# Feed-forward of a vision tower: the exponentials, the first dispatch job, the sums and the job counts are moved

### Which function is being tuned?

```python
def ffn(x, phi, w1, b1, w2, b2):          # x: (64, 49, 192)
    logits = jnp.einsum('bnd,esd->bnes', x, phi)
    dispatch = jax.nn.softmax(logits, axis=1)                       # over the tokens
    combine = softmax(logits.reshape(B, N, E * S), axis=-1)         # over all 1024 slots
    slots = jnp.einsum('bnd,bnes->besd', x, dispatch)
    h = jax.nn.gelu(jnp.einsum('besd,edh->besh', slots, w1) + b1)
    y = jnp.einsum('besh,ehd->besd', h, w2) + b2
    return jnp.einsum('besd,bnes->bnd', y, combine)
h = layernorm(h + ffn(h))
```

### What was edited?

The two exponentials become two events, that of the transposed logits (`expt`) first, and move from the end of stage 4 (before the GELU of stage 5) to stage 5 behind the rounded copy `w`. The sum over the transposed exponentials (`dt`) moves from 5.95 to 6.15, and the dispatch job of expert 0 from stage 6 to stage 7. The sums of the combine weights come in three parts, and the output and its norm half a stage later. The jobs `y` write columns 384 to 511 of the bank of `z` and no longer take part in the turns of the two banks. `free` and `ready` count exactly, over the border of the pair as well.

```diff
 JOBS = ("y", "l", "t", "w", "cd", "zt")
+IN_TURN = ("l", "t", "w", "cd", "zt")
...
-        (("t", 0), 3.55), (("t", 1), 4.65), (("exp",), 4.95), (("dt",), 5.95))]
+        (("t", 0), 3.55), (("t", 1), 4.65), (("expt",), 5.25), (("expc",), 5.26), (("dt",), 6.15))]
...
-    items += [(("cd", e), 2 * e - 1.4) for e in range(EXPERTS)]
-    return items + [(("sum",), 7.95), (("out",), STAGES + 1.35), (("norm",), STAGES + 2.5)]
+    items += [(("cd", e), 2 * e - (1.4 if e else 0.85)) for e in range(EXPERTS)]
+    return items + [(("sum", 0), 6.97), (("sum", 1), 7.97), (("sum", 2), STAGES + 0.95),
+                    (("out",), STAGES + 1.97), (("norm",), STAGES + 2.97)]
...
-    def bank(self, n):
-        return (self.first + n) % ROTATING
+    def bank(self, r, ev):
+
+        return (self.turn + turns_of(self.pairs).index((r, ev))) % ROTATING
+
+    def free(self, r, ev):
+
+        turns = turns_of(self.pairs)
+        n = turns.index((r, ev))
+        if n >= ROTATING:
+            return self.job(self.jobs[turns[n - ROTATING]] + 1)
+        before = list(self.before)
+        if not before:
+            return None
+        earlier = [i for i, x in enumerate(before) if x[1][0] in IN_TURN][n - ROTATING]
+        return self.job(earlier + 1 - len(before))
 
     def ready(self, r, *items):
 
-        return self.job(max([self.jobs[r, i] + 1 for i in items if (r, i) in self.jobs], default=0))
+
+        done = [self.jobs[r, i] + 1 for i in items if (r, i) in self.jobs]
+        done += [self.before[r + 1, i] + 1 - len(self.before) for i in items
+                 if (r, i) not in self.jobs and (r + 1, i) in self.before]
+        return self.job(max(done)) if done else None
...
+        def bank(g, r, ev):
+            return ps[:, MB + g.bank(r, ev), :] if ev[0] in IN_TURN else ps[:, ZB, HH:512]
...
                     if kind in JOBS:
-                        n = g.jobs[r, ev]
-                        b = ps[:, MB + g.bank(n), :]
-                        wait(pe, m_cp, g.job(n - ROTATING + 1))
+                        b = bank(g, r, ev)
+                        if kind in IN_TURN:
+                            wait(pe, m_cp, g.free(r, ev))
...
                     if kind == "z":
                         wait(pe, h_act, g.times(r, 2 * STAGES, 2 * i + 2))
                         wait(pe, z_cp, g.times(r, STAGES, i))
+                        if i < 2:
+                            wait(pe, m_cp, g.ready(r + 1, ("y", i)))
...
                         wait(pe, yp, g.times(r, 1, 1))
+                        if i:
+                            wait(pe, m_cp, g.ready(r, ("y", 0)))
...
-                    if kind == "exp":
+                    if kind == "expc":
                         wait(act, negmax, g.times(r, 1, 1))
                         wait(act, olink, g.times(r - 2, OLINKS, CS_READ))
                         act.activation(C[:, s, :], LS[:, :], ACT.Exp, bias=mx[:, 1:2]).then_inc(c_ex, 1)
+                    if kind == "expt":
                         wait(act, lt_sub, g.times(r, 2, 2))
                         act.activation(LT[:, :, :, :], LT[:, :, :, :], ACT.Exp).then_inc(lt_ex, 1)
...
-                    if kind == "sum":
+                    if kind == "sum" and i == 0:
                         wait(dve, c_ex, g.times(r, 1, 1))
                         ostep(1, dve.tensor_reduce(CS[:, s, :], C[:, s, :].rearrange("p (e n) -> p e n", e=EXPERTS), AX_X, ALU.add))
+                    if kind == "sum" and i == 1:
                         ostep(2, dve.tensor_reduce(ss[:, 0:1], CS[:, s, :], AX_X, ALU.add))
                         ostep(3, dve.reciprocal(ss[:, 1:2], ss[:, 0:1]))
                         ostep(4, dve.tensor_scalar(acc[:, :], B2[:, 0, :], CS[:, s, 0:1], None, ALU.mult))
-                        for e in range(1, EXPERTS):
+                    if kind == "sum" and i:
+                        for e in ((1,), (2, 3))[i - 1]:
```

More of the change, by code:

```diff
@@ L1043, in pair_items @@
                   (("w2", s), s + 2.3), (("zt", s), s + 1.4)]
-    items += [(("cd", e), 2 * e - 1.4) for e in range(EXPERTS)]
-    return items + [(("sum",), 7.95), (("out",), STAGES + 1.35), (("norm",), STAGES + 2.5)]
-ORDER = ("h", "z", "ze", "w", "w2", "out", "zt", "y", "l", "cd", "t", "exp", "dt", "sum", "norm")
+    items += [(("cd", e), 2 * e - (1.4 if e else 0.85)) for e in range(EXPERTS)]
+    return items + [(("sum", 0), 6.97), (("sum", 1), 7.97), (("sum", 2), STAGES + 0.95),
+                    (("out",), STAGES + 1.97), (("norm",), STAGES + 2.97)]
+ORDER = ("h", "z", "ze", "w", "w2", "out", "zt", "y", "l", "cd", "t", "expt", "expc", "dt", "sum", "norm")
 def ffn_stage(pairs):
@@ L1070, with turns_of @@
 STAGE_JOBS = len(jobs_of((-1, 0, 1)))
-assert STAGE_JOBS % ROTATING == 0
+def turns_of(pairs):
+    return [x for x in jobs_of(pairs) if x[1][0] in IN_TURN]
+TURNS_BEFORE_0 = len(turns_of((1,)))
+TURNS_BEFORE_1 = TURNS_BEFORE_0 + len(turns_of((0, 1)))
+assert len(turns_of((-1, 0, 1))) % ROTATING == 0
 class Stage:
@@ L1078, in __init__ @@
         self.j, self.parity = j, parity
-        self.events, self.jobs = ffn_stage(pairs), jobs_of(pairs)
+        self.pairs, self.events, self.jobs = pairs, ffn_stage(pairs), jobs_of(pairs)
         self.fixed = isinstance(j, int) and j < 1
+        self.before = jobs_of(((1,) if j == 0 else ()) if self.fixed else (-1, 0, 1))
         if self.fixed:
             self.first = JOBS_BEFORE_0 if j == 0 else 0
+            self.turn = TURNS_BEFORE_0 if j == 0 else 0
         else:
-            self.first = JOBS_BEFORE_1 - (JOBS_BEFORE_0 if pairs == (-1,) else 0)
+            last = pairs == (-1,)
+            self.first = JOBS_BEFORE_1 - (JOBS_BEFORE_0 if last else 0)
+            self.turn = TURNS_BEFORE_1 - (TURNS_BEFORE_0 if last else 0)
     def times(self, r, per, more):
```

### Where does the old version spend its time?

How to read it: one execution, slowest core, us unless ns; L and a number is a source line. 1 busy time by engine, 2 the same in 40 slices (tenths; PEclk the granted TensorE clock), 3 DMA queues, 4 the chain that set the end, 5 groups by cost and what they waited for, 6 DMA issues and landing times.

```text
span 2764.4 us, 49646 instructions
## 1 busy us (share of the span) xinstructions
PE 2457.7 (89%) x18518; PEld 1598.8 (58%) x18518; DVE 1289.6 (47%) x2922; ACT 1144.3 (41%) x1722; POOL 132.3 (5%) x236
## 2 busy tenths in 40 slices
PE   3999899999989874189999999999999999999998
PEld 1554535445353443167666666666766667666676
DVE  5333242333323235445555555555555555555554
ACT  0445344443535220244544444444444444544443
POOL 3000000000000000200000000000000000000000
PEclk9999999999999885589999999999999999999999
DMA  4435353443605000400000000000000000000000
GB/s 26 52 52 81 46 81 35 70 61 47 89 12 90 0 0 0 101 1 3 1 1 2 1 2 1 1 2 1 2 1 2 2 1 2 1 2 1 1 2 3
DMA packets 70722, 61.03 MB, mean 22 GB/s; under 512 B 42737, under 2 KB 50450, under 8 KB 70623
## 3 DMA queue, kind: packets, MB, share of 16 engines
q1 hardware_dynamic: 59800, 59.32, 14.5%
q10 hardware_dynamic: 10825, 0.31, 0.7%
HBM read 18.58 MB, written 2.41 MB: 8 GB/s over the span
## 4 chain that ended last, share of the span: by engine, by line
PE 48%; ACT 6%; DVE 2%; issue 2%; SPq 0%; DMA 0%; ACTq 0%; POOL 0%; DVEq 0%; POOLq 0%
PE psf L1321 12%; PE psf L1313 10%; PE psf L1352 9%; PE psf L1335 8%; PE psf L1344 3%; PE psf L1327 3%; ACT HF L1407 2%; PE psf L1358 2%; ACT L1400 1%; ACT L1407 1%; PE psf L1361 1%; DVE ZT L1503 1%; ACT C L1400 1%; ACT LT L1402 1%; PE psf L1349 0%
## 5 line engine op out<-in xcount | busy, mean ns | idle before, releaser
L1407 ACT ACTIVATE HF<-psf 128x768 f32<-128x768 f32 x512 | 387.4, 808 | 260.4 <-PE psf L1313 259.8
L1321 PE MATMUL psf<-HF,CT 128*64 128x384 f32 x2048 | 386.9, 499 | 0.0
L1313 PE MATMUL psf<-R,FD 64*128 64x384 f32 x3072 | 340.6, 353 | 44.1 <-DVE ZT L1503 22.6
L1313 PEld LDWEIGHTS psf<-R,FD 64*128 64x128 f32 x3072 | 257.9, 185 | 90.2 <-issue 56.7
L1352 PEld LDWEIGHTS psf<-FW,YT 128*128 128x128 f32 (+1 forms) x1280 | 211.3, 189 | 153.6 <-issue 151.7
L1352 PE MATMUL psf<-FW,YT 128*128 128x384 f32 (+1 forms) x1280 | 293.1, 358 | 1.7 <-DVE LT L1489 1.7
L1335 PE MATMUL psf<-FW,ZT 128*128 128x192 f32 x1536 | 291.9, 325 | 0.7 <-DVE ZT L1503 0.7
L1464 DVE TENSOR_TENSOR R<-psf,R 128x384 fp32r<-128x384 f32 x256 | 142.8, 558 | 292.6 <-ACT R L1394 292.6
L1335 PEld LDWEIGHTS psf<-FW,ZT 128*128 128x128 f32 x1536 | 259.0, 189 | 2.7 <-issue 1.8
L1394 ACT ACTIVATE R<-psf 128x384 fp32r<-128x384 f32 x256 | 125.7, 491 | 325.8 <-PE psf L1352 325.8
L1500 DVE COPY ZS<-psf 128x384 f32<-128x384 f32 x256 | 142.6, 557 | 229.4 <-PE psf L1321 218.6
(11 more groups left out here) (245 smaller groups left out, 2911.1 us busy)
## 6 DMA issues: line engine op xcount, KB each, us to landing
GQ<-G SPq DMA_DIRECT2D x196, 192.0 KB, 5.0
X<-in_x SPq DMA_DIRECT2D x42, 224.0 KB, 5.8
out_tokens<-fo SPq DMA_DIRECT2D x64, 36.8 KB
FW<-in_fw SPq DMA_DIRECT2D x1, 2304.0 KB, 16.1
X<-in_x SPq DMA_DIRECT2D x72, 14.0 KB, 5.7
C<-in_fw SPq DMA_DIRECT2D x2, 384.0 KB
HF<-in_fw SPq DMA_DIRECT2D x4, 192.0 KB
PH<-in_phi SPq DMA_DIRECT2D x1, 512.0 KB, 4.9
```

The source lines that it names most:

```text
L1313: ins = mm(ps[:, HB + 2 * c + img, 0:HH], D[IMG[img], e % 2, pd, P * c:P * c + P], R[IMG[img], e % 2, pr, cols], start=(n == 0), stop=(n = ...
L1321: ins = mm(ps[IMG[img], ZB, 0:HH], CT[:, i // 2 % 2, c, IMG[img]], HF[:, 2 * (i % 2) + c, img, :], start=(c == 0), stop=(c == 1))
L1407: act.activation(HF[:, 2 * (i % 2) + c, :, :], ps[:, HB + 2 * c:HB + 2 * c + 2, 0:HH], ACT.Gelu_apprx_tanh).then_inc(h_act, 1)
```

### How long did it take before?

| what | value |
|---|---|
| time, median of 3 | 2764.34 us |
| profiled execution: own time, span | 2766.21 us, 2764.4 us |
| TensorE matmul busy | 2457.7 us (89%) |
| VectorE busy | 1289.6 us (47%) |
| ScalarE busy | 1144.3 us (41%) |
| GpSimd busy | 132.3 us (5%) |
| mean granted clock of TensorE | 0.955 |
| eight stages of one pair, 1501.51 to 1550.69 us | 49.18 us |

### What did the forecast say?

TensorE was taken to bound the feed-forward. Savings of 0.73 + 0.59 + 0.45 = 1.77 us a pair, times about 31, make 55 us; less some 7 us for new small waits, the forecast was 2716 us, range 2704 to 2736.

### Faster or slower?

The edit saved 2.8% of the run time.

The changed kernel takes 2688.83 us, the median of 4 runs (2683.53 to 2689.66), against 2764.94 us before (median of 4): 76 us less. The ratio is 0.9722, with a 95% interval of 0.9705 to 0.9739. The profiled execution took 2689.66 us, its span is 2687.9 us.

What follows compares the result with a forecast made beforehand.

Steps and rivals of the forecast that it cites:

- the three places: Feed-forward, each pair: TensorE waits at stage 0's HF matmul (0.73 us), the DT transposes (0.59) and stage 6's matmul (0.64).
- The exact counts: Matmul of HF opening stage 0: exact counts remove its unneeded wait for the last ZT copy, 0.73 us a pair.
- The transposes of YP in their own columns: DT transposes behind the first YP transpose: their wait for a bank goes, 0.59 us a pair.
- The exponentials and the first dispatch job: Matmul of stage 6 waiting for the GELU: 0.45 us a pair saved, a wait of about 0.2 stays.
- "only" to move: Dispatch transposes of expert 0: they only move by one stage; no time was counted for this.
- the deduction of 7 us: Some 7 us taken off the total gain for new small waits of the reordered VectorE and ScalarE work.
- The parts of the sum lie in VectorE's idle time.: Parts of the sum on VectorE: they lie in its idle time; no time was counted for them.
- The way to a slower kernel: First transposes and sums before the ZS copy hold TensorE up 2.5 us a pair, about 2787 us; chance of slower 0.04.

### Why was the prediction right in kind and too small?

The forecast was 2716 us with a range of 2704 to 2736; the kernel took 2688.8. The direction and the three places were right, and the size was too small: 48 us forecast, 76 measured. The forecast summed idle time of TensorE, 1.77 us a pair, and TensorE's idle time in a pair did fall by 1.77 (2.14 to 0.37) in one pair and by 1.68 in the next. But the pair became 2.33 us shorter: what such waits cost beyond their idle rows, and what a moved job costs in its new place, was missing.

**The main cause.** TensorE bounds the feed-forward and stood still at three places in every pair of images; the change removes two of these waits and shortens the third. With all three put back, and everything else of the change kept, the kernel took 2762.0 us against 2763.4 for the kernel before in the same comparison, a ratio of 0.9997 (0.9988 to 1.0007). The mean pair took 49.14 us with them back, 49.14 in the kernel before and 46.80 in the changed one. Put back one at a time they cost 25.5, 30.4 and 18.3 us of feed-forward time, 74.2 together; all at once they cost 74.8.

**The exact counts.** The first matmul of HF in a pair waited for a ZT copy that it does not need. The forecast took 0.73 us a pair, the idle time in the row of the first matmul of a pair. The step from the transposes ahead of it measured 1.22 us before and 0.42 after, 0.80. With the old counts alone put back the kernel took 2712.3 us. This term was nearly right.

**The transposes of YP in their own columns.** This is the step that failed most. While the transposes of YP took one of the two banks in turn, the DT transposes behind them had to wait for the other; the forecast took 0.59 us a pair, the idle time of the DT transposes. With only this put back the kernel took 2715.5 us and the stages took 0.92 us a pair more. The step from the transpose of YP to that of DT grew by 0.76 us, since the row's idle time starts only where the modelled end of a lone transpose (0.32 us) lies, while the next one can follow 0.21 us behind its start. Another 0.11 us was a wait of the transpose of YP for the bank that the copy of R was still reading, a fourth place at which TensorE stood still; the view of waits named it only in the first pair, where it took 0.91 us. The other 0.05 is the sum of small changes in the next two stages.

**The exponentials and the first dispatch job.** The forecast counted when the GELU behind the moved exponentials would let the next matmul go, and came to 0.45 us a pair and a remaining wait of about 0.2. This counting held: the table load began 4.39 us into the stage (4.35 forecast), the matmul followed it by 6.07 us (6.07), and the wait that remained was 0.25. The step with the wait shrank by 0.39. With the exponentials and the dispatch job put back together the kernel took 2704.0 us. But the dispatch job was said "only" to move, and its move was worth 0.20 us more: it lengthens its stage by 0.61 us behind the transposes of ZS and by 0.41 behind the matmuls of HF with CT. The forecast had put this term at nothing without a reason. Why it is cheaper there was not tried.

**The number of pairs, and what was taken off.** The forecast took 31 pairs of 1.77 us, 55 us, and took 7 us off for new small waits. The eight stages shrank by 2.33 us, and the 30 pairs between the first and the last gave 70 us. The first pair gave 6.0 us; there the old counts and turns made TensorE wait 1.24, 1.03 and 0.91 us for copies of R. With the counts alone put back the 1.24 us returned, with the turns alone a wait of 1.13 and the 0.91. The last pair gave 2.0 us. New small waits there are none in the steady pairs, and one of 0.28 us in the first pair: the deduction of 7 us rested on no row. Of the 28 us that the forecast lacked, 17 are the prices, 7 the deduction, and some 6 the first and the last pair, less 1.5 us that the part ahead of the feed-forward took longer.

**"The parts of the sum lie in VectorE's idle time."** This step of the forecast is true for the changed kernel, and it missed what the new order is for. Sharing the Z bank makes the matmul of HF with CT wait for the copy of YT. With sums, output and norm in their old places and the rest of the change kept, that wait and one for ZS appeared, and the kernel took 2717.1 us; with the output alone in its old place it took 2710.9 and the wait was 0.69 us. Yet with the three old waits back, the new order gave nothing (2762.0 us against 2763.4). The later output is thus no gain of its own but the condition of another: it protects 22 us of the gain. Why such a wait is in the change at all no run here shows, since none was without it; the Trainium skill, "PSUM — Partial Sum Buffer", in the row "PSUM bank" of its table of terms, states that TensorE writing and VectorE reading the same bank and quadrant at once is a collision.

**The way to a slower kernel.** The feared loss of 2.5 us a pair, by dispatch transposes that come late and by sums that stand in front of the ZS copy, did not come: the copies of FD and CT of expert 0 ended at 1512.52 us, 0.9 us before the matmul that needs them, and the first part of the sum ended at 1510.47, before the ZS copy could start (1510.84, when the matmuls that it reads had ended). With the sums in one piece the mechanism was there, and small: TensorE waited 0.3 us for the ZS copy in every other pair.

### What carries over to other kernels?

Price a wait of the bounding engine by the step from start to start across it, less the same step at a place without a wait. The idle time in the row was 0.07 to 0.12 us less than that in the waits here, and a wait of 0.11 us had no row at all. A semaphore count that falls back to "everything before" is a wait for the last of it: count exactly the job that is needed, over the border of the loop body as well. When a removed wait rests on sharing another bank, find what now waits for the sharing, and move the other engine's long work behind the copy that frees it. That move shows no gain alone, so an experiment must undo it with the rest of the change in place, and again with the rest undone.

### What did the runs show of the hardware?

The table load for the exponentials took 1.28 us, and hardly more was seen around it: ScalarE's copy of R ended at 1501.87 us, the load ran from 1501.89 to 1503.17, and the exponential started at 1503.19. The Trainium skill, "ScalarE: Activation LUTs", section "What ACT_TABLE_LOAD costs", gives about 1283 ns for the load, with which this trace agrees, and a drain of about 1380 ns on top, which this trace does not show: the whole gap was 1.32 us, and it was no larger in any of the 60 loads of the changed kernel between 1240 and 2650 us. By the page's figure the two switches would add some 2.8 us to the wait for the GELU, an estimate from that page; the remaining wait measured 0.25 us, so the measurement decides.

The same four transposes of DT and C (the dispatch job) cost TensorE 0.61 us in front of a matmul of HF (64-row weights) and 0.41 us between two groups with 128-row operands; the group behind the transposes of C starts 0.31 us after them in the first place and 0.14 in the second. The cause stays open.
